# Graph attention with a routed feed-forward layer: edge supersteps of 512 instead of 256

## The diff under test

A superstep becomes 512 edges (four tiles), and a batch three supersteps, still twelve tiles. The stretches (windows) of the ring are 512 edges likewise: twelve stretches in place of 24, the ring's size unchanged. The number of batches is `NSTEP = (E + NB * (STEP - 1)) // STEP`, over UN and rounded up: 439 supersteps in 74 batches before, 244 in 82 after. The table rows that ScalarE and VectorE load into registers have six entries where 14 were loaded; the edge indices are loaded by three transfers a batch on four semaphores, up to 15 batches ahead in a buffer of 16. `weigh` and `accumulate` work on four tiles at a time, and VectorE's order is adapted. Some small index tiles of the third stage move into a buffer that is free by then.

```diff
-SUB = 2
+SUB = 4
 STEP = SUB * P
-UN = 6
+UN = 3
 RW = 8
-RB = 16
+ES = 4
...
-    EIR = 12
+    EIR = 16
...
-                eng.load(regs, btab[:, bass.ds(t * RB, RW + UN)])
+                eng.load(regs, btab[:, bass.ds(t * RW, 2 * UN)])
                 return split_regs(eng, regs)
...
-            LEAD = 7
-            AHEAD = 4
+            LEAD = 15
+            AHEAD = 2
...
+                    wait_for(sp, s_ei[t % ES], 16 * UN * (t // ES))
+                    own(sp, gate_sp)
                     for u in range(UN):
                         sp.dma_start(ei[:, t % EIR, u * SUB:(u + 1) * SUB, :].rearrange("p s c -> p (s c)"),
-                                     ed[bass.ds(e0[u], STEP), :].rearrange("(p s) c -> p (s c)", s=SUB)).then_inc(s_ei[t % EIR], 16)
+                                     ed[bass.ds(e0[u], STEP), :].rearrange("(p s) c -> p (s c)", s=SUB)).then_inc(s_ei[t % ES], 16)
...
-                    last = min(NBATCH, 3 * g + 2 if UN * (g + 1) + AHEAD <= RING else g + LEAD + 1)
+                    last = min(NBATCH, 4 * g + 2 if UN * (g + 1) + AHEAD <= RING else g + LEAD + 1)
...
-                            wait_for(dve, p_agg, NQ * (t - 1) + u + 1)
+                            wait_for(dve, p_agg, NQ * (t - 1) + (u + 1) * NQ // UN)
...
-                    (0, edge_marks), (0, shift_bias), (2, zeroed), (3, accumulate([4])), (0, scan_marks), (2, with_dst), (2, alpha), (0, one_hot(0)),
-                    (2, less_max), (3, accumulate([5])), (2, bounded), (2, blocks), (0, one_hot(1)),
-                    (1, presence), (2, weigh([0, 1])), (2, rescale), (0, scan), (1, candidates), (1, of_superstep),
-                    (1, with_adst), (2, weigh([2, 3])), (0, last_marks), (1, leaky), (2, accumulate([0])), (1, running), (0, last_max),
-                    (2, accumulate([1])), (1, final), (0, last_max_part(0)), (1, before), (1, node_max_part(0)), (2, weigh([4, 5])),
-                    (0, last_max_part(1)), (1, change), (1, node_max_part(1)), (2, accumulate([2])), (0, last_max_part(2)),
-                    (1, node_max_part(2)), (0, last_max_part(3)), (1, node_max_part(3)), (2, accumulate([3]))])
+                    (0, edge_marks), (0, shift_bias), (2, zeroed), (0, scan_marks), (2, with_dst), (2, alpha), (0, one_hot(0)),
+                    (2, less_max), (3, accumulate([2])), (2, bounded), (2, blocks), (0, one_hot(1)),
+                    (1, presence), (2, weigh([0])), (2, rescale), (0, scan), (1, candidates), (1, of_superstep),
+                    (1, with_adst), (2, weigh([1])), (0, last_marks), (1, leaky), (1, running), (0, last_max),
+                    (2, accumulate([0])), (1, final), (0, last_max_part(0)), (1, before), (1, node_max_part(0)), (2, weigh([2])),
+                    (0, last_max_part(1)), (1, change), (1, node_max_part(1)), (2, accumulate([1])), (0, last_max_part(2)),
+                    (1, node_max_part(2)), (0, last_max_part(3)), (1, node_max_part(3))])
...
-            lo_i = sb3("lo_i", [P, NB], I32)
+            lo_i = srcs[:, 2 * NT + P + 9 * NB:2 * NT + P + 10 * NB]
...
-            sidx = sb3("sidx", [P, NB], I32)
+            sidx = srcs[:, 2 * NT + P + 8 * NB:2 * NT + P + 9 * NB]
```

More of the change, by code:

```diff
@@ L106, in build @@
     TS = 4 * P
-    BT = NBATCH * UN + 4
+    BT = max(NBATCH * UN, NB * HEADS)
     NG6 = -(-NWIN // UN)
     assert NBATCH * UN <= TS and NWIN + NB - 1 <= NBATCH * UN and D == HEADS * HC
-    assert STEP == 256 and (NWIN + 1) * STEP <= ed.shape[0] and srcw.shape == (P, NWIN * SUB) and NWIN < TS
-    MODM = 171
+    assert STEP == 512 and 2 * UN + 2 == RW and (NWIN + 1) * STEP <= ed.shape[0] and srcw.shape == (P, NWIN * SUB) and NWIN < TS
+    MODM = 342
     FARK = 1024
     assert NWIN < FARK
-    assert RING == 24 and all((w * MODM) >> 12 == w // RING for w in range(NWIN + 1))
+    assert RING == 12 and all((w * MODM) >> 12 == w // RING for w in range(NWIN + 1))
     assert BT >= NB * HEADS
@@ L156, in build @@
         epst = sb("epst", [P, 1])
-        tabs = sb("tabs", [P, NBATCH * RB], I32)
-        btab = tabs[0:1, :]
+        tabs = sb("tabs", [P, (NBATCH + NG6) * RW], I32)
+        btab = tabs[0:1, 0:NBATCH * RW]
         etab = tabs[1:2, 0:NBATCH * RW]
@@ L163, in build @@
         ei = sb("ei", [P, EIR, NJ, 3], I32)
-        s_ei = [sem(f"s_ei{r}") for r in range(EIR)]
+        s_ei = [sem(f"s_ei{r}") for r in range(ES)]
         s_etab, s_tabs = sem("s_etab"), sem("s_tabs")
@@ L293, in by_batch @@
                     return listed(k)[:, 0:NBATCH * UN].rearrange("a (b u) -> a b u", u=UN)
-                brow = btab.rearrange("a (b c) -> a b c", c=RB)
+                brow = btab.rearrange("a (b c) -> a b c", c=RW)
                 pool.dma_start(etab.rearrange("a (b c) -> a b c", c=RW)[:, :, 0:UN], by_batch(0)).then_inc(s_etab, 16)
                 pool.dma_start(brow[:, :, 0:UN], by_batch(1)).then_inc(s_tabs, 16)
-                pool.dma_start(brow[:, :, RW:RW + UN], by_batch(2)).then_inc(s_tabs, 16)
-                pool.dma_start(brow[:, :, UN:RW], by_batch(3)[:, :, 2 * UN - RW:UN]).then_inc(s_tabs, 16)
+                pool.dma_start(brow[:, :, UN:2 * UN], by_batch(2)).then_inc(s_tabs, 16)
+                pool.dma_start(brow[:, :, 2 * UN:RW], by_batch(3)[:, :, UN - 2:UN]).then_inc(s_tabs, 16)
                 pool.dma_start(bbase[:, :], sched_f.rearrange("(a p) q -> a (p q)", a=1)[:, 0:BT].to_broadcast([P, BT])).then_inc(s_tabs, 16)
@@ L604, in split_regs @@
                 return ([eng.snap(q, min_val=0, max_val=NB - 1) for q in regs[0:UN]],
-                        [eng.snap(q, min_val=0, max_val=OFFT) for q in regs[RW:RW + UN]])
-            LEAD = 7
-            AHEAD = 4
+                        [eng.snap(q, min_val=0, max_val=OFFT) for q in regs[UN:2 * UN]])
+            LEAD = 15
+            AHEAD = 2
+            assert EIR > LEAD and 3 * UN - 1 <= RING - AHEAD
             block = c2.enter_context(nc.Block())
@@ L664, in _ @@
             def _(act):
-                regs_d = [act.alloc_register(f"act_d{u}") for u in range(RW + UN)]
+                regs_d = [act.alloc_register(f"act_d{u}") for u in range(2 * UN)]
                 def scale_old(t, r, n):
@@ L672, in take_asrc @@
                 def take_asrc(t, r, n):
-                    upto = act.value_load(btab[:, bass.ds(t * RB + RW - 1, 1)], min_val=1, max_val=NWIN)
+                    upto = act.value_load(btab[:, bass.ds(t * RW + RW - 1, 1)], min_val=1, max_val=NWIN)
                     _, off = row_regs(act, regs_d, t)
@@ L851, in edge_marks @@
                     e = ei[:, r]
-                    dve.wait_ge(s_ei[r], 16 * UN * (n + 1))
+                    dve.wait_ge(s_ei[r % ES], 16 * UN * (EIR // ES * n + r // ES + 1))
                     dve.tensor_tensor(nl[:, :, :], e[:, :, 1].unsqueeze(2).to_broadcast([P, NJ, 2]), e[:, :, 0:3:2],
@@ L1000, in change @@
                     dve.tensor_tensor(dfm[:, r % 2], mold[:, :], mfv[:, :, 1], ALU.subtract).then_inc(d_c, 1)
-                regs_b = [dve.alloc_register(f"dve_b{u}") for u in range(RW + UN)]
+                regs_b = [dve.alloc_register(f"dve_b{u}") for u in range(2 * UN)]
                 def blocks(t, r, n):
@@ L1119, in build @@
             mx, ssum, posf, ef, fsum, kept, slot, sfar = (srcs[:, 2 * NT + P + i * NB:2 * NT + P + (i + 1) * NB].bitcast(F32) for i in range(8))
-            assert 2 * NT + P + 8 * NB <= NWIN * SUB
+            assert 2 * NT + P + 10 * NB <= NWIN * SUB
             acc_t = acc[:, :].rearrange("p (t g) -> p t g", g=ROW)
```

## The computation

```python
# x: 6250 x 256, 100000 edges (src, dst), sorted by dst; 8 heads of 32
def gat(x, src, dst, W, att_src, att_dst, bias, ln_scale, ln_bias):
    h = (x @ W).reshape(N, H, C)
    a_src = einsum('nhc,hc->nh', h, att_src)
    a_dst = einsum('nhc,hc->nh', h, att_dst)
    alpha = leaky_relu(a_src[src] + a_dst[dst], 0.2)
    amax = segment_max(alpha, dst)
    ex = exp(alpha - amax[dst])
    attn = ex / (segment_sum(ex, dst)[dst] + 1e-16)
    out = segment_sum(h[src] * attn[:, :, None], dst).reshape(N, H * C) + bias + x
    return layernorm(elu(out)) * ln_scale + ln_bias

x = x + gat(layernorm(x), src, dst, ...)
x = x + ffn(layernorm(x))   # top-1 of 8 experts, capacity 1.25 T / 8, 256 -> 1024 -> 256
```

## The kernel as it stood

| | before |
|---|---|
| time, median of 3 (range) | 1928.16 us (1927.47 to 1928.76) |
| profiled execution: its time / its span | 1930.85 us / 1929.1 us |
| PE (matmul) / VectorE / ScalarE / GpSimd busy | 1497.5 / 1277.5 / 958.5 / 919.5 us |
| granted TensorE clock, mean | 0.831 of full |
| gathers (L660) | 782, 744.0 us |
| aggregating matmuls (L805) | 1776, 639.9 us |
| weighting (L1020) / accumulating (L1043) on VectorE | 444, 285.4 us / 444, 189.4 us |

### Profiler output for the unedited kernel

The page is one execution under the profiler, slowest core; times in us unless marked ns, Lnnn a source line. Parts: engine busy times, 40 slices in busy tenths (PEclk is TensorE's granted clock), DMA queues, the critical chain, the costliest instruction groups (busy, mean ns, idle before and its releaser), DMA issues. The chain is left out here.

```text
span 1929.1 us, 45461 instructions
## 1 busy us (share of the span) xinstructions
PE 1497.5 (78%) x10627; PEld 1073.6 (56%) x10627; DVE 1277.5 (66%) x4336; ACT 958.5 (50%) x3113; POOL 919.5 (48%) x990
## 2 busy tenths in 40 slices
PE   5616787777777778777777777785936999999997
PEld 4515555555555555555555555542924667666665
DVE  6526777777777777777777777779862455445444
ACT  3555666666666666666666666524651211221121
POOL 0256777666666666666666665033002432232211
PEclk9858778788788777878788878788557999999999
DMA  6344444333343333333333433060586622233300
GB/s 206 105 120 101 111 110 103 96 99 100 88 100 98 93 98 98 92 96 93 98 99 88 103 97 89 2 204 14 119 141 206 187 86 56 96 98 84 102 6 6
DMA packets 164826, 192.35 MB, mean 100 GB/s; under 512 B 81941, under 2 KB 131968, under 8 KB 164540
## 3 DMA queue, kind: packets, MB, share of 16 engines
q0 software_dynamic: 46304, 128.59, 25.3%
q1 hardware_dynamic: 117788, 61.90, 12.9%
q10 hardware_dynamic: 576, 0.39, 0.1%
HBM read 164.36 MB, written 35.61 MB: 104 GB/s over the span
## 5 line engine op out<-in xcount | busy, mean ns | idle before, releaser
L660 POOL DMA_INDIRECT G<-table,srcs x782 | 744.0, 951 | 371.5 <-issue 199.6
L805 PE MATMUL bank<-x_sb,oh 128*128 128x264 f32 x1776 | 639.9, 507 | 200.2 <-DVE x_sb L1020 187.3
L805 PEld LDWEIGHTS bank<-x_sb,oh 128*128 128x128 f32 x1776 | 399.8, 246 | 324.7 <-issue 219.6
L1020 DVE TENSOR_TENSOR x_sb<-G,bank 128x512 f32<-128x512 f32 x444 | 285.4, 684 | 24.0 <-issue 13.2
L1043 DVE TENSOR_TENSOR acc<-acc,bank 128x264 f32 x444 | 189.4, 427 | 148.9 <-PE bank L805 114.6
L1623 ACT ACTIVATE G<-bank,b1s 128x465 f32<-128x465 f32 (+1 forms) x128 | 85.7, 669 | 386.9 <-PE bank L1596 386.9
L717 ACT ACTIVATE dist<-iota_n,drel 128x128 bf16<-128x128 f32 x740 | 223.5, 386 | 0.0
L1564 POOL DMA_INDIRECT out<-ohT,tabs x64 | 67.6, 1056 | 282.6 <-DVE ohT L1676 273.5
L1556 POOL DMA_INDIRECT acc<-rows_d,tabs x64 | 64.8, 1013 | 189.8 <-POOLq L1065 135.8
L701 ACT COPY ohT<-bank 128x768 bf16<-128x768 bf16 x148 | 111.0, 801 | 81.3 <-PE bank L774 77.2
L679 ACT COPY scm<-G 128x16 f32 x444 | 60.3, 214 | 153.7 <-issue 96.0
(11 more groups left out here) (263 smaller groups left out, 2435.2 us busy)
## 6 DMA issues: line engine op xcount, KB each, us to landing
G<-table,srcs POOLq DMA_INDIRECT x782
acc<-in_L_ffn_w SPq DMA_DIRECT2D x8, 1024.0 KB, 7.6
ei<-in_ed SPq DMA_DIRECT2D x444, 3.0 KB
table<-hrow SPq DMA_DIRECT2D x49, 132.0 KB, 1.7
rows_d<-G SPq DMA_DIRECT2D x7, 899.5 KB, 14.4
out<-rows_d SPq DMA_DIRECT2D x1, 6250.0 KB
rows_d<-acc SPq DMA_DIRECT2D x6, 1024.0 KB, 9.0
G<-in_x SPq DMA_DIRECT2D x3, 1664.0 KB, 17.9
```

The costliest lines, as they stand in the source:

```text
L660: pool.indirect_dma_start(Gf2[:, o:o + ROW], None, table, bass.IndirectOffsetOnAxis(srcs[:, w * SUB + j:w * SUB + j + 1], 0)).then_inc(s_g ...
L805: mm = pe.matmul(bAG[u % 2][:, 0:ROW], oh[:, r % 2, j, :], W[:, j * ROW:(j + 1) * ROW], start=(s == 0), stop=(s == SUB - 1))
L1020: dve.tensor_tensor(W4[:, u * SUB:(u + 1) * SUB].rearrange("p s h g -> p (s h) g")[:, :, 0:HC], g, e.unsqueeze(2).to_broadcast([P, SUB * H ...
```

## A guess before measuring

The VectorE-TensorE chain, with no engine full, was taken to set the edge stage's batch period: 82 x 14.3 = 1173 us, 73 more, less perhaps 5 for a quicker ring fill, giving 1995 us, range 1945 to 2050.

## Measured

The edit cost 1.9% of the run time.

| | before | after |
|---|---|---|
| time, median of 4 | 1927.82 us | 1963.68 us |
| ratio after / before | | 1.0189 (1.0171 to 1.0206) |
| span of the profiled execution | 1929.1 us | 1964.4 us |
| mean granted TensorE clock | 0.831 | 0.860 |
| batches of the edge stage | 74 | 82 |

The kernel is 36 us slower. The intervals are read from the instruction that ends VectorE's work on the node maxima, once a batch (L944 before, L947 after). The next two fences give, for the kernel before and the kernel after, the row of this instruction in the view of one tile (minimum, median and maximum duration in ns, then the starts of its first and its last).

The account below looks back on a forecast made before the run.

Parts of the forecast that it names:

- The number of batches: Edge stage: rounding 49 node blocks up to 512 edges makes 82 batches, not 74; gain only below 13.4 us a batch.
- What shortens a batch: VectorE: three 427 ns accumulates fewer, six registers loaded instead of fourteen (part of 1.05 us); weighting about 1.1 us nearer L944.
- What lengthens it: VectorE's accumulate four short operations ahead of L944 waits for the aggregation's fourth part, not third; L944 ends 1.3 us behind it.
- what a batch saves: Whole edge-stage batch: 14.3 us forecast after the change, against 14.87 us before.
- end of the node maxima to the next weighting: Stretch from L944's end to the next weighting (L1020): 5.2 us forecast, 6.3 before.
- start of the weighting to the end of the node maxima: Stretch from the start of weighting to L944's end: 9.1 us forecast, 8.6 before.
- the first aggregation: TensorE's L805 waits for four weighted tiles instead of two, about 0.6 us.
- the node maxima end: L944's end on VectorE, forecast some 1.3 us behind the end of the aggregation's fourth part.
- The way to the other side: Shorter TensorE pauses avoid its slow matmul stretch: batch 13.0 us, kernel about 1895 us; chance of faster overall 0.14.
- the fill: Quicker fill of the ring, which may return 5 us.

## Review

### Why the prediction was right, and which term was mis-sized

The change is slower because rounding each node block up to 512 edges instead of 256 makes 82 batches of the same twelve tiles where there were 74. The kernel before with eight empty batches added, 82 in all, and nothing else of the change took 2044.8 us, 119.6 more than with 74. The batches themselves became shorter, from 15.21 to 14.20 us in the mean, which gives back 83 us; 36 us stay. At 13.62 us a batch the changed kernel is faster than before, and the place of one addition in VectorE's order decides that.

**The number of batches** was forecast as 82, with a gain only below 1100 / 82 = 13.4 us a batch. Right in kind. The bound was a little low: it took 14.87 us, the batch of one row, for all of them, and the mean before is 15.21 us, so the even point lies near 71 x 15.21 / 79 = 13.7 us.

**What shortens a batch** was forecast as three accumulates fewer and a shorter register load, with the weighting about 1.1 us nearer to the end of the node maxima before it. Measured from the start of that last instruction: 614.95 - 609.75 = 5.20 us, where it was 619.88 - 613.39 = 6.49; over all intervals behind the third batch 5.32 us in the mean, where it was 6.68. Both causes are real. With the accumulates doubled, so that VectorE does six such additions a batch again, the changed kernel took 71 us more, and with fourteen registers loaded again 79 us more. Each of the two also lowered TensorE's granted clock, from 0.86 to 0.81 and to 0.84, so neither number is the time on VectorE alone. Together they are more than the 83 us gained, and the next point is a part that the new order gives back; they were measured apart, not together, and need not add up. The wider weighting saves little: two instructions of 512 elements took 1.28 us, one of 1024 takes 1.22. The Trainium skill, page "VectorE: DVE Perf Modes", section "The TRN2 errata", says that an instruction reading SBUF pays a fixed extra once, however large its tile; the trace agrees in the direction, with 0.06 us for a pair that runs back to back.

**What lengthens it** was forecast as the accumulate that stands ahead of the last steps of the node maxima and now waits for the fourth part of the aggregation. Right, and without it the change would have been a small gain. In the kernel before, the accumulate that waits for the fourth part stands behind those steps; with it put there again, the changed kernel took 1915.7 us beside 1924.8 for the kernel before, 46 us less than without that move. TensorE's wait for the node maxima fell from 91.6 to 48.4 us per 1000 us, and VectorE's idle time ahead of its first step that uses TensorE's result from 44.2 to 3.4 us.

**The term that was mis-sized** is what a batch saves: 14.87 - 14.3 = 0.57 us was forecast, and 15.21 - 14.20 = 1.01 us was measured in the mean (0.97 us between the medians). The forecast added up two stretches, and both came out better for the change, over all intervals behind the third batch:

| stretch of a batch | forecast before, after | measured mean before, after |
|---|---|---|
| end of the node maxima to the next weighting | 6.3, 5.2 us | 6.48, 5.14 us |
| start of the weighting to the end of the node maxima | 8.6, 9.1 us | 8.74, 9.06 us |

The first saved 1.34 us where 1.1 was forecast. The second, where the coarser steps stand, grew by 0.32 us where 0.5 was forecast. The single forecasts behind that 0.5 were near: the first aggregation starts 0.54 us later (1.36 us behind the start of the weighting in place of 0.82; 0.6 was forecast), and the node maxima end 1.2 us behind the fourth part (1.3 was forecast). Between the two, from the first aggregation to the end of its fourth part (a part is two tiles, four matmul instructions), TensorE needs 622.47 - 616.31 = 6.16 us in one batch of the trace after, where one of the trace before took 627.39 - 620.70 = 6.69. The first part is still slow there: 2.12 us at a granted clock of 0.50, behind a pause of 2.27 us, against 1.11 us at 1.00 for four such instructions later in the batch. The Trainium skill, page "TensorE: Matmul & The Clock Gate", section "What's actually happening", gives the engine two clocks, 1.2 GHz when idle and 2.4 GHz when busy; 2.12 against 1.11 us agrees with that. The second and third part run in one stretch of 2.47 us at a granted clock of 0.80, where they took 624.64 + 1.13 - 622.38 = 3.39 us before: 2.02 us at 0.50 for the second, a wait of 0.24 us for an accumulate, and 1.13 us for the third.

The way to the other side that was named, that shorter pauses keep TensorE's slow stretch away, thus came true in part. The granted clock of the stage rose from 0.81 to 0.86 between 200 and 1200 us, but the first part still takes about 2.1 us in more than half of the batches, after as before. The forecast put this rise at nothing. How much of the missing 0.44 us a batch it is, and how much is work saved on VectorE, no run separates.

In sum, 82 batches of 14.3 us against 74 of 14.87 were forecast, 73 us more, less 5 for the fill. The batch after came out near the forecast (14.20 us in the mean). The batch before did not: its mean is 15.21 us, for 14.87 is a typical batch, and those at a loop's start take 17.7 to 18.7 us. That 14.3 lies so near the mean after is in part luck. It was built on a typical batch, and a typical batch after takes 13.97 us (the median); the rest are dearer batches, of 16.5 to 16.8 us at a loop's start and some of about 15.3 us in which the accumulates wait for TensorE. Over 82 batches 0.44 us is 36 us; the 8 added batches cost 3 us more than at 14.87, and the fill gave 3 us, not 5. The direction and the range (1945 to 2050) were right; the middle was 31 us too high.

**Another explanation of the loss**, that the gathers set the pace, batches are cheap and only the coarser steps cost, falls: eight empty batches without a gather cost 119.6 us.

### What to carry to other kernels

Before making a step coarser, count how many steps the rounding makes, and price a step by the mean interval from step to step in the trace, loops' starts and waits included: 11% more batches were worth 120 us here. When a producer hands over in larger pieces, look at every consumer that stands in front of the next hand-over; one accumulate moved behind four short operations was worth 46 us, more than the whole loss. A sequencer's register load on a chain between two engines can cost like an instruction: eight registers more cost 79 us here.

### What was not expected of the hardware

The time of a register load depended on where the row lay. With rows of fourteen registers 64 bytes apart, the idle time ahead of the instruction behind it was 1.05 us. With rows 60 bytes apart it was 2.91 us in three batches of four and 1.05 us in the fourth, and the kernel took 101 us more (2146.2 against 2044.8 us), with a mean interval from batch to batch of 16.47 against 15.19 us. Counted from the table's start, every fourth such row begins at a multiple of 16 bytes, which fits; other spacings were not tried. Six registers from rows 32 bytes apart took 0.54 us, and fourteen in three loads of six, six and two about 1.1 us.
